# Two buffers for the attention outputs and their reciprocals, and the normalization of an older unit placed later

**Profile.** One profiled execution on the slowest core, in us unless ns is written; L12 is line 12 of the kernel. 1 busy time (PEld: TensorE's weight loads), 2 busy tenths in 40 slices (PEclk: granted clock), 3 DMA queues, 4 the chain that ended last, 5 costly groups with the idle time before them and its releaser, 6 DMA issues.

```text
span 3351.6 us, 35203 instructions
## 1 busy us (share of the span) xinstructions
PE 3039.6 (91%) x12968; PEld 2203.5 (66%) x12968; DVE 1987.9 (59%) x2687; ACT 1611.2 (48%) x1926; POOL 217.8 (6%) x152
## 2 busy tenths in 40 slices
PE   8999969888888888888888888896999999999998
PEld 7888865555555555555555555555888888888887
DVE  6787857667676777666767766673424334244242
ACT  4333326555555555555555655562434344344342
POOL 3322200000000000000000000004300000000000
PEclk9999979999999999999999999998999999999999
DMA  5545442221222122212221222205123223222221
GB/s 204 159 154 185 145 153 86 64 63 51 64 63 63 51 64 66 63 50 62 66 68 56 65 63 64 79 27 179 52 92 94 68 75 103 78 78 72 76 67 47
DMA packets 238405, 282.83 MB, mean 84 GB/s; under 512 B 34912, under 2 KB 143968, under 8 KB 237344
## 3 DMA queue, kind: packets, MB, share of 16 engines
q1 hardware_dynamic: 232992, 270.18, 26.3%
q10 hardware_dynamic: 5248, 10.49, 0.9%
HBM read 195.66 MB, written 84.67 MB: 84 GB/s over the span
## 4 chain that ended last, share of the span: by engine, by line
PE 53%; DVE 12%; DMA 11%; issue 6%; ACT 3%; SPq 1%; POOL 0%; ACTq 0%; DVEq 0%; POOLq 0%
PE ps L1434 13%; PE ps L1417 13%; PE ps L1375 12%; DMA rlb<-l_scratch 7%; PE ps L1350 7%; DVE p_lo L1187 4%; PE ps L1362 4%; PE ps L1393 4%; DVE p_hi L1181 3%; DMA l_scratch<-lt 2%; ACT p_r L1012 2%; DVE oa L1136 1%; DVE osb L1158 1%; SPq L881 1%; ACT gated L1065 1%
## 5 line engine op out<-in xcount | busy, mean ns | idle before, releaser
L1012 ACT ACTIVATE prob<-ps 128x1024 f32<-128x1024 f32 x512 | 510.1, 1028 | 343.7 <-PE ps L1350 343.7
L1012 ACT ACTIVATE p_r<-ps 128x1024 f32<-128x1024 f32 x512 | 482.9, 1030 | 395.2 <-PE ps L1350 395.2
L1350 PE MATMUL ps<-qT,kT 110*128 110x512 f32 x2048 | 627.1, 419 | 33.9 <-DMA qT<-m_scratch 18.7
L1375 PE MATMUL ps<-p_hi,vx 128*101 128x512 f32 x1024 | 450.9, 440 | 195.3 <-DVE oa L1136 195.3
L1187 DVE TENSOR_TENSOR p_lo<-p_r,p_hi 128x1024 fp32r<-128x1024 f32 x512 | 613.3, 1219 | 0.0
L1350 PEld LDWEIGHTS ps<-qT,kT 110*128 110x128 f32 x2048 | 401.2, 201 | 214.0 <-issue 51.4
L1181 DVE CAST p_hi<-p_r 128x1024 fp32r<-128x1024 f32 x512 | 344.1, 683 | 200.4 <-ACT p_r L1012 200.4
L1361 PE MATMUL ps<-prob,vp 128*64 128x512 f32 x1024 | 453.2, 595 | 0.0
L1362 PE MATMUL ps<-prob,vp 128*37 128x512 f32 x1024 | 451.7, 594 | 0.0
L1375 PE MATMUL ps<-p_lo,vx 128*101 128x512 f32 x1024 | 443.7, 433 | 0.0
L1434 PE MATMUL ps<-a_hi,w 128*128 128x512 f32 x1296 | 415.4, 393 | 0.0
(11 more groups left out here) (163 smaller groups left out, 3770.7 us busy)
## 6 DMA issues: line engine op xcount, KB each, us to landing
w_raw<-w SPq DMA_DIRECT2D x144, 320.0 KB, 2.9
qk_hi_scratch<-aw SPq DMA_DIRECT2D x32, 576.0 KB, 3.1
qk_lo_scratch<-aw SPq DMA_DIRECT2D x32, 576.0 KB, 4.4
kT<-qk_hi_scratch SPq DMA_DIRECT2D x128, 144.0 KB
qT<-qk_hi_scratch SPq DMA_DIRECT2D x128, 144.0 KB
v_scratch<-stv SPq DMA_DIRECT2D x32, 512.0 KB, 2.6
vp<-v_scratch SPq DMA_DIRECT2D x16, 1024.0 KB, 9.4
xb<-xT SPq DMA_DIRECT2D x8, 1280.0 KB, 10.5
```

The costliest lines, as they stand in the source:

```text
L1012: act.activation(out, ps[:, 2 * slot:2 * slot + 2, :].rearrange("p a b -> p (a b)"), ACT.Exp).then_inc(exp_done, 1)
L1350: mm = pe.matmul(ps[:, 2 * (entry % RING) + h, :], kT[r][:, h, kt * P:(kt + 1) * P], qT[:, u % 2, h], start=True, stop=True)
L1375: mm = pe.matmul(out[0:VW], vx[r][:, j, h, 0:VW], part[:, h * BLK:(h + 1) * BLK], start=j == 0 and n == 0, stop=j == NS - 1 and n == 1)
```

**Old kernel.**

| what | us |
|---|---|
| median of 3 runs (lowest to highest) | 3338.09 (3330.2 to 3343.49) |
| the profiled execution's own time | 3353.46 |
| span of the profiled execution | 3351.6 |
| PE (TensorE matmul) busy in it | 3039.6 (91%) |
| DVE (VectorE) busy | 1987.9 (59%) |
| ACT (ScalarE) busy | 1611.2 (48%) |

**Computes.**

```python
mod = silu(c) @ ada_w.T + ada_b        # shift, scale, gate for the attention and for the MLP, gates through tanh
h = modulate(rmsnorm(x, g1, D), scale_msa, shift_msa)
q, k, v = heads(h @ qkv_w.T + qkv_b)
q = rmsnorm(q, qg, HEAD_DIM) * HEAD_DIM ** (-0.5)
k = rmsnorm(k, kg, HEAD_DIM)
attn = jax.nn.softmax(jnp.einsum('bhqd,bhkd->bhqk', q, k), axis=-1)
o = jnp.einsum('bhqk,bhkd->bhqd', attn, v).transpose(0, 2, 1, 3).reshape(B, N, D)
x = x + gate_msa[:, None, :] * (o @ proj_w.T + proj_b)
h2 = modulate(rmsnorm(x, g2, D), scale_mlp, shift_mlp)
x = x + gate_mlp[:, None, :] * (gelu(h2 @ fc1_w.T + fc1_b) @ fc2_w.T + fc2_b)
```

**Change tried.**

`osb` and `rlb` become two buffers each, picked by the parity of the unit; the second pair takes room in the lower part of SBUF. The semaphore of the stores is split in two by the same parity. `finish_o(u - 2)` moves from the start of unit u to behind its fourth split step, ahead of `combine(u - 1)`. The first load for the projection (`load_o(0)`) moves ahead of a store, and the last `combine` and `finish_o` change places behind the loop. Three semaphores of the first phase, which nothing waits for, are dropped (not shown).

```diff
@@ -683,8 +683,8 @@
     OS = VX + 16 * NS * VP
     oa = at("oa", [VW, BLK], F32, OS)
     ob = at("ob", [VW, BLK], F32, OS + 4 * BLK)
-    osb = at("osb", [VW, BLK], F32, OS + 8 * BLK)
-    rlb = at("rlb", [VW, BLK], F32, OS + 12 * BLK)
+    osb = [None, at("osb1", [VW, BLK], F32, OS + 8 * BLK)]
+    rlb = [None, at("rlb1", [VW, BLK], F32, OS + 12 * BLK)]
     lt = at("lt", [P, BLK // 64], F32, OS + 16 * BLK)
     LATE = (OS - W2) // (8 * D)
     W2_FROM = (0, 2, 8, LATE)
@@ -706,6 +706,7 @@
     here[0] = SQ
     rb0 = at("rb0", [P, BLK], F32, here[0])
     sq0 = following("sq0", [P, 2, BLK], F32R)
+    osb[0], rlb[0] = following("osb0", [VW, BLK]), following("rlb0", [VW, BLK])
     assert here[0] <= OB
 
     here[0] = low_end
@@ -738,7 +739,7 @@
     vhi_done, v_split, phi_done, plo_done = sem("vhi_done"), sem("v_split"), sem("phi_done"), sem("plo_done")
     oa_evac, ob_evac, o_shift, o_comb = sem("oa_evac"), sem("ob_evac"), sem("o_shift"), sem("o_comb")
     o_mul, o_hi_done, o_fin = sem("o_mul"), sem("o_hi_done"), sem("o_fin")
-    lt_ld, l_rec, l_st, l_ld, o_dma = sem("lt_ld"), sem("l_rec"), sem("l_st"), sem("l_ld"), sem("o_dma")
+    lt_ld, l_rec, l_st, l_ld, o_dma = sem("lt_ld"), sem("l_rec"), sem("l_st"), sem("l_ld"), [sem(f"o_dma{j}") for j in range(2)]
 
     o_ld, x_ld = sem("o_ld"), [sem(f"x_ld{j}") for j in range(2)]
     proj_mm, pgate_done, x1_done = sem("proj_mm"), sem("pgate_done"), sem("x1_done")
@@ -874,21 +875,21 @@
                 sp.wait_ge(o_comb, 2 * u + 2)
                 for h in range(2):
                     sp.dma_start(lt[64 * h:64 * h + 64],
-                                 osb[64 * h + HD:64 * h + HD + 1].rearrange("a (p j) -> a p j", p=64)).then_inc(lt_ld, 16)
+                                 osb[u % 2][64 * h + HD:64 * h + HD + 1].rearrange("a (p j) -> a p j", p=64)).then_inc(lt_ld, 16)
                 sp.wait_ge(l_rec, u + 1)
                 sp.dma_start(l_s.rearrange("h (p j) -> (h p) j", p=64), lt[:]).then_inc(l_st, 16)
                 sp.wait_ge(l_st, 16 * u + 16)
-                sp.dma_start(rlb[0:64], l_s[0].partition_broadcast(64)).then_inc(l_ld, 16)
-                sp.dma_start(rlb[64:VW], l_s[1].partition_broadcast(VW - 64)).then_inc(l_ld, 16)
+                sp.dma_start(rlb[u % 2][0:64], l_s[0].partition_broadcast(64)).then_inc(l_ld, 16)
+                sp.dma_start(rlb[u % 2][64:VW], l_s[1].partition_broadcast(VW - 64)).then_inc(l_ld, 16)
 
             def store(u):
 
                 it, r, c = place(u)
                 sp.wait_ge(o_fin, u + 1)
-                for out, part in ((oh_s, rlb), (ol_s, osb)):
+                for out, part in ((oh_s, rlb[u % 2]), (ol_s, osb[u % 2])):
                     for h in range(2):
                         sp.dma_start(out[HD * (2 * it + h):HD * (2 * it + h + 1), r * N + BLK * c:r * N + BLK * (c + 1)],
-                                     part[64 * h:64 * h + HD]).then_inc(o_dma, 16)
+                                     part[64 * h:64 * h + HD]).then_inc(o_dma[u % 2], 16)
 
             def load_w2(a, b):
 
@@ -936,11 +937,12 @@
                 if u == LAST:
                     sp.wait_ge(s_mm, NT * LAST)
                     load_x(0)
+                if u == LAST:
+                    for j in range(2):
+                        sp.wait_ge(o_dma[j], ODMA * (LAST - 2) // 2)
+                    load_o(0)
                 if u > 1:
                     store(u - 2)
-                if u == LAST:
-                    sp.wait_ge(o_dma, ODMA * (LAST - 2))
-                    load_o(0)
                 if u > 0:
                     spread_sums(u - 1)
                 if u == LAST + 3:
@@ -965,7 +967,8 @@
                     if i == 0 and k == 2:
                         store(NU - 1)
                     if i == 0 and k == 4:
-                        sp.wait_ge(o_dma, ODMA * NU)
+                        for p in range(2):
+                            sp.wait_ge(o_dma[p], ODMA * NU // 2)
                         load_w2(LATE, FC)
                     if k == 2 and blocks_in(i):
                         sp.wait_ge(out_dma[(i - 1) % 2], 16 * ((i - 1) // 2 + 1))
@@ -980,7 +983,8 @@
             for r in range(B):
                 pool.memset(f32(kT[r][96:PKW]), 1.0).then_inc(kones, 1)
                 pool.wait_ge(kones, r + 1)
-            pool.memset(osb[:], 0.0).then_inc(osb_zero, 1)
+            for j in range(2):
+                pool.memset(osb[j][:], 0.0).then_inc(osb_zero, 1)
             pool.wait_ge(wp_ld, 16)
             for k in range(KC):
                 pool.wait_ge(fv_mm, NW * (C + 2 * k))
@@ -1137,15 +1141,16 @@
 
             def combine(u):
 
+                out, moved = osb[u % 2], rlb[u % 2]
                 dve.wait_ge(oa_evac, u + 1)
                 dve.wait_ge(ob_evac, u + 1)
-                wait(dve, o_dma, ODMA * u)
-                dve.tensor_copy(rlb[0:HD + 1], oa[64:VW]).then_inc(o_shift, 1)
-                dve.tensor_copy(rlb[64:VW], ob[0:HD + 1]).then_inc(o_shift, 1)
+                wait(dve, o_dma[u % 2], ODMA * (u // 2))
+                dve.tensor_copy(moved[0:HD + 1], oa[64:VW]).then_inc(o_shift, 1)
+                dve.tensor_copy(moved[64:VW], ob[0:HD + 1]).then_inc(o_shift, 1)
                 dve.wait_ge(o_shift, 2 * u + 1)
-                dve.tensor_tensor(osb[0:HD + 1], oa[0:HD + 1], rlb[0:HD + 1], ALU.add).then_inc(o_comb, 1)
+                dve.tensor_tensor(out[0:HD + 1], oa[0:HD + 1], moved[0:HD + 1], ALU.add).then_inc(o_comb, 1)
                 dve.wait_ge(o_shift, 2 * u + 2)
-                dve.tensor_tensor(osb[64:VW], ob[64:VW], rlb[64:VW], ALU.add).then_inc(o_comb, 1)
+                dve.tensor_tensor(out[64:VW], ob[64:VW], moved[64:VW], ALU.add).then_inc(o_comb, 1)
 
             def invert_sums(u):
 
@@ -1154,12 +1159,13 @@
 
             def finish_o(u):
 
+                out, inverse = osb[u % 2], rlb[u % 2]
                 dve.wait_ge(l_ld, 32 * u + 32)
-                dve.tensor_tensor(osb[:], osb[:], rlb[:], ALU.mult).then_inc(o_mul, 1)
+                dve.tensor_tensor(out[:], out[:], inverse[:], ALU.mult).then_inc(o_mul, 1)
                 dve.wait_ge(o_mul, u + 1)
-                dve.tensor_copy(rlb[:].bitcast(F32R), osb[:]).then_inc(o_hi_done, 1)
+                dve.tensor_copy(inverse[:].bitcast(F32R), out[:]).then_inc(o_hi_done, 1)
                 dve.wait_ge(o_hi_done, u + 1)
-                dve.tensor_tensor(osb[:].bitcast(F32R), osb[:], rlb[:], ALU.subtract).then_inc(o_fin, 1)
+                dve.tensor_tensor(out[:].bitcast(F32R), out[:], inverse[:], ALU.subtract).then_inc(o_fin, 1)
 
             def split_v(g):
 
@@ -1246,11 +1252,9 @@
             with dve.If(dve.value_load(unbounded[0:1, 0:1], min_val=0, max_val=1) > 0):
                 row_maxima_vector(dve)
 
-            dve.wait_ge(osb_zero, 1)
+            dve.wait_ge(osb_zero, 2)
             split_v(0)
             for u in range(NU):
-                if u > 1:
-                    finish_o(u - 2)
                 high_p(u, 0)
                 high_p(u, 1)
                 low_p(u, 0)
@@ -1261,6 +1265,8 @@
                 high_p(u, 3)
                 low_p(u, 2)
                 low_p(u, 3)
+                if u > 1:
+                    finish_o(u - 2)
                 if u > 0:
                     combine(u - 1)
                 if u % C == 2 and u // C + 1 < NG:
@@ -1285,13 +1291,13 @@
                     add_proj(0, 2 * (u - LAST))
             reciprocal(0, 0)
             reciprocal(0, 1)
-            finish_o(NU - 2)
             take_oa(NU - 1)
             for m in range(KC):
                 normed(0, m)
+            add_proj(1, 0)
             combine(NU - 1)
-            add_proj(1, 0)
             add_proj(1, 1)
+            finish_o(NU - 2)
             for m in range(KC):
                 h_low(0, m)
             invert_sums(NU - 1)
```

More of the change, by code:

```diff
@@ L167, in qkv_phase @@
         cb_mm, cb_done = sem("cb_mm"), sem("cb_done")
-        mod_mm, mod_add, mod_one, mod_done = sem("mod_mm"), sem("mod_add"), sem("mod_one"), sem("mod_done")
-        dot_done, modn_add, modn_one = sem("dot_done"), sem("modn_add"), sem("modn_one")
+        mod_mm, mod_add, mod_one = sem("mod_mm"), sem("mod_add"), sem("mod_one")
+        dot_done, modn_add = sem("dot_done"), sem("modn_add")
         gain_a, gain_c, gain_d = sem("gain_a"), sem("gain_c"), sem("gain_d")
@@ L526, in _ @@
                 turned_low(NTILES - 1)
-                dve.tensor_scalar(mod[:, SCALE_MLP], mod[:, SCALE_MLP], 1.0, None, ALU.add).then_inc(modn_one, 1)
+                dve.tensor_scalar(mod[:, SCALE_MLP], mod[:, SCALE_MLP], 1.0, None, ALU.add)
                 dve.wait_ge(late_ld, 48)
@@ L531, in _ @@
                     dve.tensor_tensor(gate_b[:, j], mod[:, g], b_t[:].unsqueeze(2).to_broadcast([P, KC, B]),
-                                      ALU.mult).then_inc(mod_done, 1)
+                                      ALU.mult)
             @block.tensor
```

**Outcome.** Change in run time: -8.7%.

| | before | after |
|---|---|---|
| median, us | 3334.55 (3330.2 to 3343.49, 4 runs) | 3044.09 (3041.82 to 3047.92, 4 runs) |
| span of the profiled execution, us | 3351.6 | 3039.9 |
| PE (TensorE matmul) busy, us | 3039.6 (91%) | 2926.1 (96%) |

The ratio is 0.9127, with a 95% interval of 0.9103 to 0.9151: 290 us less. The two profiled executions differ by more, 311.7 us, because that of before (3353.46) lay 19 us above its median and that of after (3041.82) did not.

What follows compares the result with a forecast made beforehand. TensorE was taken to set the attention's pace, interrupted by VectorE's late copy. From 3338 us, 195 (stall), 83 (clock's 123 less 40 for new waits) and 7 (behind the attention) were subtracted: 3053, forecast as 3055, between 3010 and 3135.

Steps and rivals of the forecast that it cites:

- The cause: In the attention, VectorE's wait for the reciprocals' broadcast (310.3 us) delays its accumulator copy, for which TensorE waits 195.3 us.
- The stall costs twice: In the attention, TensorE's stall also lowers the granted clock behind it: nearly all of 195 us plus most of 123 us.
- The allowance of 40 us for new waits: In the attention, some 40 us taken off the expected gain, since scores and exponentials will run closer together.
- the 318: In the attention, 195 us of stall and about 123 us of clock loss together, before 40 us are taken off.
- VectorE's 2 us ahead of the copy: In each attention unit, about 2 us of VectorE's multiplication work also leaves the path ahead of the accumulator copy.
- Room on VectorE: In each attention unit, VectorE's unchanged 19.1 us of work fits within the some 22 us that TensorE needs.
- The route to a slower kernel: Before the fifth split step, late sums block VectorE; 5.4 us per unit gives about 3364 us; slower by over 0.5%: 0.03.
- Behind the attention: After the attention, the last combination no longer waits 9.5 us for a store; 7 us counted, as other transfers follow.
- The sum: Whole kernel: 3338 less 195, 83 and 7 gives 3053 us.

**Why the prediction was right, and where its sizes were off.**

**The cause.** In the kernel before, VectorE stood still for about 5 us at the start of each unit, until the reciprocals of an older unit had been broadcast (310.3 us in 62 waits). Its copy of the accumulator out of PSUM stands behind that in its program, and TensorE waited for the copy (195.3 us in 60 waits). The prediction named this chain, and it is the main cause: with the normalization moved back to the start of the unit, and the two buffers kept, both waits came back (296.6 and 182.8 us) and the kernel took 3326 us, against 3340 for the kernel before in the same rounds and 3044 with the change.

**The stall costs twice.** The prediction counted the 195 us of the stall and up to 123 us for the clock, which was 0.50 at 1407 to 1408 us, behind a stall, and 0.93 over the attention. This held too. After the change TensorE's busy time in the attention was 110.8 us less for the same number of matmuls (1427.55 against 1538.34). With the stall filled by repeated matmuls and all else as before, the clock was 1.00 and the kernel took 76 us less, although TensorE did more work. After the change the clock was 0.99. The two levels are 1.2 and 2.4 GHz. The Trainium skill, TensorE: Matmul & The Clock Gate, section "HAM oscillation — how this bites in real kernels", describes a loop whose waits put TensorE back to half clock in each iteration. By that rule, the clock comes back once TensorE's idle stretch goes; the traces agree, with 0.93 before, 0.99 after, and 1.00 where the stretch was filled. The page "TensorE: Matmul & The Clock Gate" of the Trainium skill, under "Loop structure matters more than you think", also lists the copy out of PSUM as work that does not put TensorE back to the lower clock. The trace of after agrees, where TensorE never waits for the copy; in that of before TensorE waited for the copy in 60 units and the clock was 0.93 over the attention, and the measurement decides: it depends on what stands ahead of the copy in VectorE's program.

**The allowance of 40 us for new waits was too large.** The prediction took 40 us off the 318 and so expected the attention to become 278 us shorter; it became 299.4 us shorter. TensorE got no new wait in the attention apart from 14.4 us once for a load of the projection (11.1 before); scores and exponentials do not collide (13.2 us of waits, 12.8 before). So 19 us of the 318 were missing, not 40: 12 because the clock gave back 111 us and not 123, and 7 because TensorE's idle time fell by 188.6 us (219.7 to 31.1) and not by 195, nearly all of it at that load (14.4 and 3.4 us after, 11.1 and 0.4 before).

**VectorE's 2 us ahead of the copy.** The prediction counted it as a help that this work, too, leaves the path. It is none, and this step of it was wrong, though no term of the sum hung on it. With the normalization of a still older unit at the start, so that the work stays ahead of the copy and only the wait is gone, the attention took 1458.9 us against 1458.6. VectorE had idle time there anyway: it waits 2.10 us for the first exponentials after the change, and 0.31 us where the work stands ahead of them.

**Room on VectorE.** 19.1 us per unit against some 22 us of TensorE: right. The unit now takes 22.5 us, of which TensorE is busy for 22.29. The route to a slower kernel, the sums late and VectorE blocked in each unit, did not come about; the one wait for the sums in VectorE's whole trace is 3.6 us, behind the attention.

**Behind the attention** 7 us were counted, and the trace shows 7.4. Before, the last combination waited 9.5 us for a store to land. The chain that ended last, after, shows why less than that was gained (start us, us, what):

```profile
1991.25 4.52 DMA lt<-osb
...
2002.24 9.03 DMA w_raw<-w
```

The wait for the store is gone, but the transfer of the last sums follows the same four stores in the queue and takes 4.52 us (1.7 before), and the load of weights behind it 9.03 us (10.44 before).

**The sum.** 3053 us came out of the terms and 3044.09 was measured. This is closer than the terms deserve, and in part luck. They were read from a trace of 3353 us and subtracted from a median of 3338. Trace against trace the prediction's 285 us stand against 311.7, too few by 21 for the attention, 5 ahead of it and hardly any behind it; median against median (3334.55 and 3044.09) the gain was 290 us, so that the large allowance and the slow profiled execution nearly cancelled.

**What each half of the change brings.** The move alone, with one buffer, took 3090 us against 3340; VectorE then waits 203.8 us for stores inside the attention. All the rest of the change without the move (the second buffers, the first load for the projection issued earlier, the last combination ahead of the last normalization but one) took 3326 us. Together they gave 3044. By the ratios (0.9257, 0.996 and 0.9127) that rest is worth 0.0130 of some 3340 us, about 43 us, once the move is made, and about 13 us without it. How much of it is the buffers' and how much comes from the new order at the end no run shows.

**What to carry to other kernels.**

When a fast engine waits for a short copy, read what stands ahead of the copy in the other engine's program: here a 5 us wait for a DMA round trip, in front of a 0.7 us copy that everything needed. Move the work that waits for the transfer behind the copy, or let it serve an older iteration; the work itself may stay ahead where the engine would idle anyway. Price such a stall with the clock behind it: here it was 195 us of stall, and for matmuls at the lower clock 93 us more by the kernel with the stall filled, or 111 us by TensorE's busy time before and after.

**What the runs showed of the hardware.**

Six repeats of a pair of matmuls in each of 63 units made the kernel 76 us faster (ratio 0.9778, 0.9739 to 0.9817). TensorE was busy for 1610 us of the attention instead of 1538 and yet the attention was 93 us shorter, since its clock was 1.00 instead of 0.93. It is no way to build a kernel, as removing the stall brought 290 us, but it shows that the clock's loss is a cost of its own.

A store of four parts, 288 KB in all, held VectorE for 3.18 us from the end of its last input to the permission to overwrite the buffer, issue included. Over 62 such waits the mean was 3.3 us. I had estimated 6 us, from a stretch in which the queue took about 4 us to issue the four parts while the DMA engines were 0.69 to 0.80 busy.
